# Row sums of an attention layer through sums made by GpSimd, and one weight load moved late

## Chip, core and metric

One core of one Trainium2 chip. The metric is the time of one execution on the device in microseconds (us). Three runs of the kernel before gave 2127.99, 2128.00 and 2128.39 us, a median of 2128.0 us.

## What is computed

Four layers with residuals on x of 8 x 256 x 512 in fp32. The change touches the second of them and the weights of the third:

```
# layer 0: attention, 16 heads of 16; layer 1: attention, 8 heads of 32, q = k = v:
q = xt @ Wq.T;  scores = scale * q q^T, masked;  attn = softmax(scores)
ctx = attn @ q;  out = ctx @ Wo.T
# layer 2: GRU over 256 steps
gi = x @ W_ih + b_ih;  gh = h @ W_hh + b_hh
r = sigmoid(i_r + h_r); z = sigmoid(i_z + h_z); n = tanh(i_n + r * h_n)
h = (1 - z) * n + z * h
# layer 3: pooling of blocks, a projection, a layer norm
```

## The kernel before

The first 1000 us are the two attention layers, written as one order of steps (`at_slot`, `PLAN`, `ORDER`) that all engines walk. A batch has 6 units of 4 heads: 0 to 3 of layer 0, 4 and 5 of layer 1. A unit has 4 slots, one for each block `kc` of 128 keys, so an iteration has 24 slots; slots 16 to 23 hold layer 1, and they treat the batch before the one whose layer 0 was in slots 0 to 15. TensorE's order in a slot is: two score matmuls (`score`, bank `ST`), two matmuls for row maxima (`max`, bank `MX`, of a unit 7 slots ahead), the products of probabilities and values of the slot before (`av`), every fourth slot a transpose of the maxima (`maxT`), two more `score`, two more `max`, and then what the slot has besides: `den` and `finish` (normalising) in slots 17 and 21 among others, `back` in 18, `values` in 19 and 22, `proj` of k1 in 20 and 21.

ScalarE turns each score bank into probabilities, `pr[:, kc % 2, i]` (L447), one of two buffers for each head `i`. In layer 1 `av` multiplies the same probabilities by a tile of ones as well: four matmuls into `DN` (L550) behind the four into `AV` (L547), for each `kc`. Four matmuls with 32 columns of weights each run side by side; an fp32 matmul has two records in the trace, so a group shows as x8. After the last `kc` ScalarE copies `AV` and then `DN` to `raw` and `rawd` (L455, L457), and `den` (L557) reads `rawd`.

GpSimd's order is: `split_row`, which takes a unit's transposed maxima in two parts (L336, L338) and issues two small DMAs into rows of Q (L347), in slots 17 and 21 among others; `back`, which adds layer 0's output to x^T (L363), in slot 18; and `proj` of k1, two products with the mask (L355), in slots 20 and 21. A score of a unit waits for those small DMAs.

SyncE's queue issues the other DMAs in order, waiting as it goes: the pieces of q and k out to DRAM, then back, stacked for the 3-term products. `preload` stands at the start, behind the stacks of batch 0, and loads among others `wihZ`, the update gate's input weights (1 MB); behind it in that queue stands the load of batch 1's input, `xin`. `preload_late` stands behind the stack of the last unit and loads `wih` (2 MB) over K0. The GRU begins with the products of `wihZ`. After two slots without `max` steps (the last iterations have none left to do) only the scores, `av` and `DN` remain in layer 1's slots; so it is for batches 6 and 7.

Of the kernel before, what the change touches and what calls it, by code (L numbers as in the profile page):

```python
# [3 lines left out]


def attention_layers(nc, xT, K0, ident, to_clear, cleared, preload, preload_late, xt_in, x, mask, wq0, wk0, wv0, b0, wq1, wo1, ident_in):

    fp32 = mybir.dt.float32
    f32r = mybir.dt.float32r
# [3 lines left out]
    P = 128  # L13
# [19 lines left out]
    with ExitStack() as ctx:  # L33
# [16 lines left out]
        ones = sb("ones", [P, 32])  # L50
        zero = sb("zero", [16, P])
        sel = sb("sel", [P, 4])
        Q0 = sb("Q0", [P, HEADS[0] // 2, T], f32r)
        K1 = sb("K1", [P, HEADS[1], T], f32r)
        Q1 = sb("Q1", [P, HEADS[1], T], f32r)
        SIDES = ("q0", "k0", "k1", "q1")
# [8 lines left out]
        nmp = sb("nmp", [16, 2, 2, P], f32r)  # L65
        ident_r = sb("ident_r", [P, P], f32r)
        pr = sb("pr", [P, 2, 4, T])
        raw = sb("raw", [P, T])
        rawd = sb("rawd", [P, T])
        rd = sb("rd", [P, 16])  # L70
# [14 lines left out]
        w0_in, weights, const, masks_in, masks_out, xT_in = (sem(n) for n in ("w0_in", "weights", "const", "masks_in", "masks_out", "xT_in"))  # L85
        mx_mm, mx_red, mxT_mm, nm_row, nm_split = (sem(n) for n in ("mx_mm", "mx_red", "mxT_mm", "nm_row", "nm_split"))
        st_mm, exped, av_mm, raw_ev, rawd_ev = (sem(n) for n in ("st_mm", "exped", "av_mm", "raw_ev", "rawd_ev"))
        den_mm, fin_mm, rden, yn = (sem(n) for n in ("den_mm", "fin_mm", "rden", "yn"))
        proj_mm, hi_ev, lo_ev, q1_ev = (sem(n) for n in ("proj_mm", "hi_ev", "lo_ev", "q1_ev"))
        v_mm, v_ev, back_mm, x1_sum, ctx_ev, out_mm, xT_sum, y0_added = (sem(n) for n in (  # L90
# [21 lines left out]
        def at_slot(s):  # L112

            w, kc = divmod(s, KC)
            (u, qb, o), = [(u, qb, OFF[u] + (1 if KC * u - LEAD + qb < 0 else 0))
                           for u in range(NU) for qb in range(KC) if (KC * u - LEAD + qb) % SLOTS == s]
            top = [("max", (u, qb, i), o) for i in range(4)]
            pw, pk = divmod((s - 1) % SLOTS, KC)
            st = [("score", (w, kc, i), OFF[w]) for i in range(4)]

            steps = [st[0], st[1], top[0], top[1], ("av", (pw, pk), OFF[pw] - (1 if s == 0 else 0))]
            if qb == 0:

                before = (u - 1) % NU
                t = KC * before - LEAD + KC
                steps.append(("maxT", (before,), OFF[before] + (1 if t < 0 else 0)))
            steps += [st[2], st[3], top[2], top[3]]
            if kc == 1:
                before = (w - 1) % NU
                o = OFF[before] - (1 if w == 0 else 0)  # L130
                if UNITS[before][0] == 1:
                    steps.append(("den", (before,), o))
                steps.append(("finish", (before,), o))
            extra = {1: [("proj", ("q0", 0), 1)], 2: [("proj", ("k0", 0), 1)],
                     3: [("proj", ("q0", 1), 1)], 4: [("proj", ("k0", 1), 1)],
                     6: [("back", (1, 0), -2), ("back", (1, 1), -2)], 7: [("out", (0,), -2)], 8: [("out", (1,), -2)],
                     9: [("values", (1, 0), -1)], 10: [("values", (1, 1), -1)],
                     18: [("back", (0, 0), 0), ("back", (0, 1), 0)],
                     19: [("values", (0, 0), 1)], 20: [("proj", ("k1", 0), 0)], 21: [("proj", ("k1", 1), 0)],
                     22: [("values", (0, 1), 1)]}  # L140
            return steps + extra.get(s, [])
# [7 lines left out]
        for name, a, b in ORDER:  # L149
            kinds = [name]  # L150
            if name in ("back", "values"):
                kinds.append((name, a[0]))
            if name == "av" and a[1] == KC - 1:
                kinds.append("raw")
                if UNITS[a[0]][0] == 1:
                    kinds.append("rawd")
            for k in kinds:
                totals[k] = totals.get(k, 0) + 1
                number[k, a, b] = totals[k]

        def wait(eng, signal, kind, a, b, per=1):
            n = number.get((kind, a, b))
# [157 lines left out]
        def _(pool):  # L320
# [28 lines left out]
            def proj(b, bank, s, m):  # L349
                if s == "k1":  # L350
# [3 lines left out]
                    for half in (hi, lo):  # L354
                        pool.tensor_tensor(half["q1"][:, m], half["k1"][:, m].bitcast(fp32), mbc[:], ALU.mult).then_inc(q1_ev, 1)  # L355

            def back(b, bank, L, m):
                if L == 0 and m == 0:
                    if b == 0:
                        pool.wait_ge(xT_in, 16)  # L360
                    wait(pool, yn, "finish", (LAST0,), b)
                    o = xT[:, :, :, b]
                    pool.tensor_tensor(o, o, yT[0][:], ALU.add).then_inc(y0_added, 1)  # L363
            pool.wait_ge(const, 48 + CONST)
            Walk(pool).run(dict(maxT=split_row, proj=proj, back=back))

        @block.vector
        def _(dve):
# [72 lines left out]
        def _(act):  # L441
            def score(b, bank, w, kc, i):
                n = number["score", (w, kc, i), b]

                wait_count(act, av_mm, number["av", (w, kc), b] - 2)
                act.wait_ge(st_mm, n)
                act.activation(pr[:, kc % 2, i], ST[n % 3][:, :], ACT.Exp, scale=SCALE[UNITS[w][0]]).then_inc(exped, 1)  # L447

            def av(b, bank, w, kc):
                if kc != KC - 1:  # L450
                    return

                wait_count(act, fin_mm, number["raw", (w, kc), b] - 1)
                wait(act, av_mm, "av", (w, kc), b)
                act.copy(raw[:], AV[:, :]).then_inc(raw_ev, 1)  # L455
                if UNITS[w][0] == 1:
                    act.copy(rawd[:], DN[:, :]).then_inc(rawd_ev, 1)  # L457

            def max_row(b, bank, u):
# [26 lines left out]
            def back(b, bank, L, m):  # L486
                if L == 1:
                    wait(act, back_mm, "back", (1, m), b)
                    act.copy(ctxs[:, m], bank[:, :]).then_inc(ctx_ev, 1)
            Walk(act).run({"score": score, "av": av, "maxT": max_row, "proj": proj, "values": values, "back": back})  # L490

        @block.tensor
        def _(pe):
# [39 lines left out]
            def av(b, bank, w, kc):  # L533

                L, g = UNITS[w]
                if kc == 0:

                    wait_count(pe, raw_ev, number["raw", (w, KC - 1), b] - 1)
                    if L == 1:
                        wait_count(pe, rawd_ev, number["rawd", (w, KC - 1), b] - 1)  # L540
                    wait(pe, v_ev, "values", (L, 1), b)
                wait(pe, exped, "score", (w, kc, 3), b)
                for i in range(4):
                    h = 4 * g + i
                    r = slice(32 * i, 32 * i + (17 if L == 0 else 32))
                    v = va[:, kc, h, :] if L == 0 else vb[:, kc, 32 * h:32 * h + 32]
                    last = pe.matmul(AV[r, :], v, pr[:, kc % 2, i, :], start=kc == 0, stop=kc == KC - 1)  # L547
                if L == 1:
                    for i in range(4):
                        last = pe.matmul(DN[32 * i:32 * i + 32, :], ones[:], pr[:, kc % 2, i, :], start=kc == 0, stop=kc == KC - 1)  # L550
                last.then_inc(av_mm, 1)

            def den(b, bank, u):
                wait(pe, rawd_ev, "rawd", (u, KC - 1), b)
                walk.clear()
                for qb in range(KC):
                    last = pe.matmul(bank[:, 4 * qb:4 * qb + 4], rawd[:, tok(qb)], sel[:], start=True, stop=True)  # L557
                last.then_inc(den_mm, 1)
# [44 lines left out]
            def out_(b, bank, m):  # L603
                wait(pe, ctx_ev, ("back", 1), (1, 1), b)
                walk.clear()
                for h in range(2):
                    for k in range(2):
# [2 lines left out]

            pe.wait_ge(w0_in, 48)
            walk = Walk(pe)
            walk.run({"max": max_, "maxT": max_t, "score": score, "av": av, "den": den, "finish": finish, "proj": proj,
                      "values": values, "back": back, "out": out_})

def recurrent_and_last_layer(nc, xT, kept, loaded, w_hh, wk, wo, rowc, cols, out):
# [531 lines left out]
def build(nc, d, out):  # L1148
# [4 lines left out]
    with ExitStack() as ctx:  # L1153
        def sb(name, shape, dt=fp32):
# [3 lines left out]

        place = nc.sbuf_base
        K0 = sb("K0", [P, 8, 512], f32r)  # L1160
        kept = dict(wihZ=sb("wihZ", [P, C, D]), identz=sb("identz", [P, P]), bT=sb("bT", [P, 2, 3 * C]), bz=sb("bz", [P, 2, D]),
                    h_in=sb("h_in", [P, C, B]), bn=sb("bn", [P, D]), wih=nc.alloc_sbuf_tensor_at("wih", [P, C, 2 * D], fp32, offset=place))
        loaded = {n: ctx.enter_context(nc.semaphore(f"loaded_{n}")) for n in ("small", "wihZ", "wih", "cleared")}

        def preload(sp):
            w_ih = d["w_ih"]
            sp.dma_start(kept["wihZ"][:], w_ih[:, :, D:2 * D]).then_inc(loaded["wihZ"], 16)
            sp.dma_start(kept["bT"][:, 0], d["b_ih"]).then_inc(loaded["small"], 16)
            sp.dma_start(kept["bT"][:, 1], d["b_hh"]).then_inc(loaded["small"], 16)
            for j in range(2):  # L1170
# [5 lines left out]

        def preload_late(sp):
            w_ih = d["w_ih"]
            for i, g in enumerate((0, 2)):
                sp.dma_start(kept["wih"][:, :, D * i:D * (i + 1)], w_ih[:, :, D * g:D * (g + 1)]).then_inc(loaded["wih"], 16)  # L1180
        attention_layers(nc, xT, K0, kept["identz"], kept["bn"], loaded["cleared"], preload, preload_late, *(d[n] for n in ATTENTION))
        recurrent_and_last_layer(nc, xT, kept, loaded, *(d[n] for n in RECURRENT), out)


# [24 lines left out]
```

## Time and profile before

| | |
|---|---|
| median of three runs | 2128.0 us |
| the profiled execution, its own time | 2128.24 us |
| its span, first to last instruction | 2126.4 us |
| TensorE busy | 1990.2 us |
| VectorE, ScalarE, GpSimd busy | 1167.4, 800.5, 330.5 us |
| mean granted TensorE clock | 0.957 of 2.4 GHz |

Read it by stage: to about 1000 us attention, then the GRU to about 2065 us, then the last layer. A busy share is a mean over stages; for the change the stage to read is layer 1's eight slots in each of eight batches, and there the timelines of TensorE, GpSimd and ScalarE side by side.

### The profile page before, as it was taken

The page shows a single profiled execution, that of the slowest core. Times are in us where ns is not written, and L with a number is a line of the kernel's source. Part 1 is how long each engine was busy: PE and PEld are TensorE (multiplying, and loading weights), DVE is VectorE, ACT ScalarE, POOL GpSimd, SP SyncE. Part 2 cuts the span into 40 slices and gives each one's busy share as a digit, 9 for nine tenths or more (in the row PEclk, how much of TensorE's full clock was granted, in tenths as well). Part 3 has the DMA queues.
Part 4 walks back from the last instruction along what each step waited for, and adds up shares of the span by engine and source line. Part 5 has one row for each costly group of instructions (what it writes and reads, how often), then busy time and mean ns, then how long its engine had stood idle before and what let it go on. Part 6 is the DMA issues. An engine that isn't in the chain of part 4 may idle for free. (4 is left out here: it accounts for less than half of the span.)

```text
span 2126.4 us, 78437 instructions
## 1 busy us (share of the span) xinstructions
PE 1990.2 (94%) x34228; PEld 1302.4 (61%) x34228; DVE 1167.4 (55%) x3601; ACT 800.5 (38%) x2131; POOL 330.5 (16%) x787
## 2 busy tenths in 40 slices
PE   5788999999999999988999999999999999999887
PEld 2333444444444444444888887888878888788755
DVE  3536666666667576541355555555555555555546
ACT  0435555555555565623222222222222222222224
POOL 0021212112121112110111111111111111111103
PEclk7788999999999999978999999999999999999995
DMA  4525252524243433041100000000000000000002
GB/s 132 186 75 165 61 163 60 157 72 150 81 140 90 126 104 94 24 139 53 55 4 4 4 4 4 4 4 4 4 4 4 4 4 4 4 4 4 4 3 79
DMA packets 55408, 121.27 MB, mean 57 GB/s; under 512 B 11351, under 2 KB 11991, under 8 KB 51472
## 3 DMA queue, kind: packets, MB, share of 16 engines
q1 hardware_dynamic: 51992, 115.43, 18.0%
q8 instruction: 269, 4.41, 0.8%
q0 software_dynamic: 3072, 0.82, 0.2%
q14 instruction: 75, 0.61, 0.1%
HBM read 77.55 MB, written 37.85 MB: 54 GB/s over the span
## 5 line engine op out<-in xcount | busy, mean ns | idle before, releaser
L391 DVE TENSOR_REDUCE mx<-MX 128x1 f32<-128x512 f32 x768 | 486.2, 684 | 216.9 <-PE MX L511 216.4
L842 PE MATMUL gate<-whh,state 128*8 128x128 f32 x16384 | 495.3, 273 | 28.3 <-DVE state L776 28.3
L842 PEld LDWEIGHTS gate<-whh,state 128*8 128x8 f32 x16384 | 421.4, 90 | 134.8 <-DVE state L776 109.8
L447 ACT ACTIVATE pr<-ST 128x512 f32<-128x512 f32 x768 | 412.2, 600 | 176.8 <-PE ST L531 175.8
L511 PE MATMUL MX<-K,Q 51*128 51x512 f32 (+1 forms) x768 | 250.4, 474 | 25.4 <-DMA Q<-d_rows 18.4
L842 PE MATMUL pg<-whh,state 128*8 128x128 f32 x8192 | 270.6, 273 | 0.0
L756 DVE STREAM_TRANSPOSE trn<-gate 128x128 f32<-128x128 f32 x256 | 81.1, 317 | 328.5 <-PE gate L842 328.5
L531 PE MATMUL ST<-Q,K 53*128 53x512 f32 (+1 forms) x768 | 244.2, 489 | 14.7 <-ACT pr L447 11.9
L802 ACT ACTIVATE rg<-pre 128x32 f32<-128x32 f32 x256 | 58.7, 229 | 482.9 <-DVE pre L758 482.9
L531 PEld LDWEIGHTS ST<-Q,K 53*128 53x128 f32 (+1 forms) x768 | 100.0, 188 | 215.3 <-ACT pr L447 119.3
L842 PEld LDWEIGHTS pg<-whh,state 128*8 128x8 f32 x8192 | 223.9, 90 | 0.0
L730 POOL TENSOR_TENSOR xT<-xT,state 128x32 f32<-128x32 f32 x256 | 65.0, 254 | 867.7 <-DVE state L779 867.7
L511 PEld LDWEIGHTS MX<-K,Q 51*128 51x128 f32 (+1 forms) x768 | 110.6, 195 | 123.2 <-DVE mx L391 47.0
L807 ACT ACTIVATE by<-trn 128x16 f32<-128x16 f32 x512 | 111.4, 218 | 137.1 <-DVE trn L777 136.5
L828 PE MATMUL pg<-xT,wih 128*128 128x256 f32 x512 | 150.0, 409 | 0.0
L547 PE MATMUL AV<-pr,va 128*17 128x512 f32 x1024 | 138.0, 611 | 1.3 <-ACT pr L447 1.2
L336 POOL TENSOR_TENSOR nmp<-nm,zero 16x128 fp32r<-16x128 f32 x48 | 21.5, 447 | 633.5 <-ACT nm L463 633.5
L804 ACT ACTIVATE plus<-pre 128x32 f32<-128x32 f32 x256 | 59.2, 231 | 142.9 <-DVE pre L766 142.9
L828 PEld LDWEIGHTS pg<-xT,wih 128*128 128x128 f32 x512 | 85.1, 189 | 38.2 <-issue 32.6
L851 PE MATMUL pg<-giZ,identz 128*8 128x128 f32 x2048 | 102.9, 273 | 0.0
L855 PE MATMUL gate<-bn,ones_b 128*8 128x128 f32 x2048 | 102.9, 273 | 0.0
L779 DVE TENSOR_TENSOR_SCAN state<-by,plus 128x32 f32<-128x32 f32 x256 | 57.6, 225 | 72.7 <-ACT by L807 72.7
(156 smaller groups left out, 1974.6 us busy)
## 6 DMA issues: line engine op xcount, KB each, us to landing
d_q<-hi_q SPq DMA_DIRECT2D x32, 256.0 KB
d_q<-lo_q SPq DMA_DIRECT2D x32, 256.0 KB
d_k<-hi_k SPq DMA_DIRECT2D x32, 256.0 KB
d_k<-lo_k SPq DMA_DIRECT2D x32, 256.0 KB
K<-d_k SPq DMA_DIRECT2D x64, 128.0 KB
Q<-d_q SPq DMA_DIRECT2D x64, 128.0 KB
K<-d_k SPq DMA_DIRECT2D x16, 512.0 KB
Q<-d_q SPq DMA_DIRECT2D x16, 512.0 KB
```

The source lines that it names most:

```text
L391: dve.reduce_max(mx[:, u, col:col + 1], bank[:, :], AX.X).then_inc(mx_red, 1)
L447: act.activation(pr[:, kc % 2, i], ST[n % 3][:, :], ACT.Exp, scale=SCALE[UNITS[w][0]]).then_inc(exped, 1)
L511: pe.matmul(bank[:, :], Q[r, h, tok(qb)], K[r, h, :], start=True, stop=True).then_inc(mx_mm, 1)
L531: pe.matmul(ST[n % 3][:, :], K[r, h, tok(kc)], Q[r, h, :], start=True, stop=True).then_inc(st_mm, 1)
L547: last = pe.matmul(AV[r, :], v, pr[:, kc % 2, i, :], start=kc == 0, stop=kc == KC - 1)
L730: pool.tensor_tensor(xT[:, :, t, :], xT[:, :, t, :], state[:, (t + 1) % 2, :, :, 1], ALU.add).then_inc(s_acc, 1)
L756: dve.transpose(trn[:, R, :], psR[:, 0:P]).then_inc(s_tr, 1)
L807: a.activation(by[:, half(z), :, 1], tr[Z][:, half(z)], ACT.Sigmoid).then_inc(s_z[z], 1)
L828: last = pe.matmul(gb[i % 2][:, 0:TG * B], wih[:, n, (m if m < C else m - C) * P:(m + 1 if m < C else m - C + 1) * P], xT[:, n, TG * blk:T ...
L842: last = pe.matmul(bank[32 * j:32 * j + B, 0:P], state[:, q, c, :, 1], whh[:, c, o:o + P], start=first, stop=done)
L851: pe.matmul(psZ[t % 2][32 * j:32 * j + B, 0:P], identz[:, B * (t % TZ):B * (t % TZ) + B], giZ[:, t // TZ % RZ, P * j:P * (j + 1)], start=T ...
L855: pe.matmul(psN[32 * j:32 * j + B, 0:P], ones_b[:], bn[:, P * j:P * (j + 1)], start=True, stop=False)
```

## The change

In layer 1 GpSimd adds the probabilities of two key blocks, `pr2[:, i] = pr[:, 0, i] + pr[:, 1, i]` (step `sum`, at the end of the slots with odd `kc`), and TensorE multiplies `pr2` by the ones in a step of its own, `dn`, at the end of the slots with even `kc`: two groups for a unit in place of four. ScalarE may write a probability buffer again when its sum has been taken, and copies `DN` at the `dn` step. `pr2` takes 8 KB of each partition; to make room, `wihZ` is laid over Q0 and loaded in `preload_late`, ahead of `wih`.

```
--- before.py
+++ after.py
+        pr2 = sb("pr2", [P, 4, T])
...
             steps += [st[2], st[3], top[2], top[3]]
+            if UNITS[w][0] == 1 and kc % 2 == 1:
+                steps += [("sum", (w, kc // 2, i), OFF[w]) for i in range(4)]
+            if kc % 2 == 0:
+                of = w if kc > 0 else (w - 1) % NU
+                if UNITS[of][0] == 1:
+                    steps.append(("dn", (of, 0 if kc > 0 else 1), OFF[of] - (1 if kc == 0 and w == 0 else 0)))
...
+            def sum_(b, bank, w, p, i):
+                wait_count(pool, dn_mm, number["dn", (w, p), b] - 1)
+                wait(pool, exped, "score", (w, 2 * p + 1, i), b)
+                pool.tensor_tensor(pr2[:, i], pr[:, 0, i], pr[:, 1, i], ALU.add).then_inc(pr_sum, 1)
...
                 wait_count(act, av_mm, number["av", (w, kc), b] - 2)
+                wait_count(act, pr_sum, sums_before[(w, kc, i), b])
...
                 act.copy(raw[:], AV[:, :]).then_inc(raw_ev, 1)
-                if UNITS[w][0] == 1:
+            def dn(b, bank, w, p):
+                if p == 1:
+                    wait(act, dn_mm, "dn", (w, p), b)
                     act.copy(rawd[:], DN[:, :]).then_inc(rawd_ev, 1)
...
-                if L == 1:
-                    for i in range(4):
-                        last = pe.matmul(DN[32 * i:32 * i + 32, :], ones[:], pr[:, kc % 2, i, :], start=kc == 0, stop=kc == KC - 1)
                 last.then_inc(av_mm, 1)
+            def dn(b, bank, w, p):
+                if p == 0:
+                    wait_count(pe, rawd_ev, number["rawd", (w, 1), b] - 1)
+                wait(pe, pr_sum, "sum", (w, p, 3), b)
+                for i in range(4):
+                    last = pe.matmul(DN[32 * i:32 * i + 32, :], ones[:], pr2[:, i, :], start=p == 0, stop=p == 1)
+                last.then_inc(dn_mm, 1)
...
         K0 = sb("K0", [P, 8, 512], f32r)
-        kept = dict(wihZ=sb("wihZ", [P, C, D]), ...
+        Q0 = sb("Q0", [P, 8, 512], f32r)
+        kept = dict(wihZ=nc.alloc_sbuf_tensor_at("wihZ", [P, C, D], fp32, offset=place + 4 * 8 * 512), ...
         def preload(sp):
-            w_ih = d["w_ih"]
-            sp.dma_start(kept["wihZ"][:], w_ih[:, :, D:2 * D]).then_inc(loaded["wihZ"], 16)
...
         def preload_late(sp):
             w_ih = d["w_ih"]
+            sp.dma_start(kept["wihZ"][:], w_ih[:, :, D:2 * D]).then_inc(loaded["wihZ"], 16)
```

## Rows read from the trace of the kernel before

**Rows 1.** The page: span of the profiled execution.

```profile
span 2126.4 us, 78437 instructions
```

**Rows 2.** Groups by line and form, 0 to 1050 us: busy us, mean ns.

```profile
L447 ACT ACTIVATE pr<-ST 128x512 f32<-128x512 f32 x768 | 412.2, 600 | 176.8 <-PE ST L531 175.8 <-issue 0.2
...
L550 PE MATMUL DN<-pr,ones 128*32 128x512 f32 x512 | 66.7, 592 | 0.0
...
L355 POOL TENSOR_TENSOR hi_q<-hi_k,mbc 128x512 fp32r<-128x512 f32 x16 | 20.4, 1276 | 130.7 <-issue 116.8 <-DVE lo_k L425 14.0
```

**Rows 3.** Busy time in layer 1's slots, batch 3, then 7; PEclk is third from last.

```profile
566.43:610.17 43.74, 42.41 (x246) 18.63 (x244) 24.32 (x42) 21.41 (x43) 11.85 (x13) 1.00 0.22 59
...
960.32:989.31 28.99, 25.92 (x169) 9.26 (x168) 1.06 (x3) 15.92 (x31) 1.84 (x4) 0.98 0.01 2
```

**Rows 4.** Timeline of TensorE, layer 1 of batch 3: start us, us, engine, line.

```profile
566.43 1.07 PE L547 MATMUL AV<-pr,vb 128*32 128x512 f32 x8
567.32 1.04 PE L550 MATMUL DN<-pr,ones 128*32 128x512 f32 x8
568.17 0.38 PE L518 MATMUL MX<-identz,mx 128*16 128x128 f32 x2
...
574.39 0.65 PE L600 MATMUL MX<-identz,yT 128*128 128x128 f32 x4
...
585.57 1.99 PE L576 MATMUL MX<-x,w 128*128 128x512 f32 x4
...
598.79 1.99 PE L586 MATMUL MX<-w,xin 128*128 128x256 f32 x8
```

**Rows 5.** Timeline of GpSimd in the same stretch.

```profile
568.95 0.45 POOL L336 TENSOR_TENSOR nmp<-nm,zero 16x128 fp32r<-16x128 f32 x1 [12.45 <-ACT nm L463]
...
569.87 1.00 POOL L347 DMA_DIRECT2D Q<-nmp  x2
571.68 2.96 POOL L363 TENSOR_TENSOR xT<-xT,yT 128x1024 f32<-128x1024 f32 x1 [0.81 <-DVE yT L414]
589.04 1.28 POOL L355 TENSOR_TENSOR hi_q<-hi_k,mbc 128x512 fp32r<-128x512 f32 x1 [14.39 <-issue]
...
591.51 0.45 POOL L336 TENSOR_TENSOR nmp<-nm,zero 16x128 fp32r<-16x128 f32 x1
...
592.43 1.21 POOL L347 DMA_DIRECT2D Q<-nmp  x2
```

**Rows 6.** Timeline of TensorE in batch 0, layer 0, around a wait.

```profile
110.57 1.05 PE L547 MATMUL AV<-pr,va 128*17 128x512 f32 x8
...
113.28 1.05 PE L547 MATMUL AV<-pr,va 128*17 128x512 f32 x8
...
117.48 0.50 PE L531 MATMUL ST<-Q,K 53*128 53x512 f32 x2 [2.71 <-issue]
117.91 1.78 PE L547 MATMUL AV<-pr,va 128*17 128x512 f32 x8
...
121.88 1.91 PE L547 MATMUL AV<-pr,va 128*17 128x512 f32 x8
```

**Rows 7.** TensorE in stretches there: us, busy (x), PEclk, DMA share, GB/s.

```profile
118.00:122.00 4.00, 3.68 (x16) 0.51 0.40 108
122.00:126.00 4.00, 4.00 (x20) 0.63 0.40 103
```

**Rows 8.** Timeline of TensorE: the wait for batch 1's input, and the tail.

```profile
76.55 3.78 PE L576 MATMUL MX<-xin,w 128*128 128x512 f32 x4 [10.54 <-DMA xin<-in_x_dram]
...
903.32 1.88 PE L576 MATMUL MX<-x,w 128*128 128x512 f32 x4
...
948.48 1.22 PE L511 MATMUL MX<-K,Q 97*128 97x512 f32 x2 [4.32 <-DMA Q<-d_rows]
```

**Rows 9.** DMA issues: size, us to landing. Then all engines, 60 to 80 us.

```profile
wihZ<-in_w_ih_dram SPq DMA_DIRECT2D x1, 1024.0 KB, 17.5
...
60.00:80.00 20.00, 9.46 (x25) 3.47 (x24) 4.85 (x8) 3.52 (x7) 1.97 (x4) 0.50 0.82 315
```

More of the change, by code:

```diff
@@ L3, with attention_layers @@
 from contextlib import ExitStack
-def attention_layers(nc, xT, K0, ident, to_clear, cleared, preload, preload_late, xt_in, x, mask, wq0, wk0, wv0, b0, wq1, wo1, ident_in):
+def attention_layers(nc, xT, K0, Q0, ident, to_clear, cleared, preload, preload_late, xt_in, x, mask, wq0, wk0, wv0, b0, wq1, wo1, ident_in):
     fp32 = mybir.dt.float32
@@ L52, in attention_layers @@
         sel = sb("sel", [P, 4])
-        Q0 = sb("Q0", [P, HEADS[0] // 2, T], f32r)
         K1 = sb("K1", [P, HEADS[1], T], f32r)
@@ L87, in attention_layers @@
         st_mm, exped, av_mm, raw_ev, rawd_ev = (sem(n) for n in ("st_mm", "exped", "av_mm", "raw_ev", "rawd_ev"))
+        pr_sum, dn_mm = sem("pr_sum"), sem("dn_mm")
         den_mm, fin_mm, rden, yn = (sem(n) for n in ("den_mm", "fin_mm", "rden", "yn"))
@@ L154, in attention_layers @@
                 kinds.append("raw")
-                if UNITS[a[0]][0] == 1:
-                    kinds.append("rawd")
+            if name == "dn" and a[1] == 1:
+                kinds.append("rawd")
             for k in kinds:
@@ L159, in attention_layers @@
                 number[k, a, b] = totals[k]
+        sums_of, sums_before = {}, {}
+        for name, a, b in ORDER:
+            if name == "sum":
+                sums_of[a[2]] = number["sum", a, b]
+            elif name == "score":
+                sums_before[a, b] = sums_of.get(a[2], 0)
         def wait(eng, signal, kind, a, b, per=1):
@@ L364, in _ @@
             pool.wait_ge(const, 48 + CONST)
-            Walk(pool).run(dict(maxT=split_row, proj=proj, back=back))
+            Walk(pool).run({"maxT": split_row, "proj": proj, "back": back, "sum": sum_})
         @block.vector
@@ L489, in back @@
                     act.copy(ctxs[:, m], bank[:, :]).then_inc(ctx_ev, 1)
-            Walk(act).run({"score": score, "av": av, "maxT": max_row, "proj": proj, "values": values, "back": back})
+            Walk(act).run({"score": score, "av": av, "dn": dn, "maxT": max_row, "proj": proj, "values": values, "back": back})
         @block.tensor
@@ L538, in av @@
                     wait_count(pe, raw_ev, number["raw", (w, KC - 1), b] - 1)
-                    if L == 1:
-                        wait_count(pe, rawd_ev, number["rawd", (w, KC - 1), b] - 1)
                     wait(pe, v_ev, "values", (L, 1), b)
@@ L547, in av @@
                     last = pe.matmul(AV[r, :], v, pr[:, kc % 2, i, :], start=kc == 0, stop=kc == KC - 1)
-                if L == 1:
-                    for i in range(4):
-                        last = pe.matmul(DN[32 * i:32 * i + 32, :], ones[:], pr[:, kc % 2, i, :], start=kc == 0, stop=kc == KC - 1)
                 last.then_inc(av_mm, 1)
+            def dn(b, bank, w, p):
[5 more added lines that the diff above has]
+                last.then_inc(dn_mm, 1)
             def den(b, bank, u):
-                wait(pe, rawd_ev, "rawd", (u, KC - 1), b)
+                wait(pe, rawd_ev, "rawd", (u, 1), b)
                 walk.clear()
@@ L612, in _ @@
             walk = Walk(pe)
-            walk.run({"max": max_, "maxT": max_t, "score": score, "av": av, "den": den, "finish": finish, "proj": proj,
+            walk.run({"max": max_, "maxT": max_t, "score": score, "av": av, "dn": dn, "den": den, "finish": finish, "proj": proj,
                       "values": values, "back": back, "out": out_})
@@ L1160, in build @@
         K0 = sb("K0", [P, 8, 512], f32r)
-        kept = dict(wihZ=sb("wihZ", [P, C, D]), identz=sb("identz", [P, P]), bT=sb("bT", [P, 2, 3 * C]), bz=sb("bz", [P, 2, D]),
+        Q0 = sb("Q0", [P, 8, 512], f32r)
+        kept = dict(wihZ=nc.alloc_sbuf_tensor_at("wihZ", [P, C, D], fp32, offset=place + 4 * 8 * 512), identz=sb("identz", [P, P]), bT=sb("bT", [P, 2, 3 * C]), bz=sb("bz", [P, 2, D]),
                     h_in=sb("h_in", [P, C, B]), bn=sb("bn", [P, D]), wih=nc.alloc_sbuf_tensor_at("wih", [P, C, 2 * D], fp32, offset=place))
@@ L1178, in preload_late @@
             w_ih = d["w_ih"]
+            sp.dma_start(kept["wihZ"][:], w_ih[:, :, D:2 * D]).then_inc(loaded["wihZ"], 16)
             for i, g in enumerate((0, 2)):
                 sp.dma_start(kept["wih"][:, :, D * i:D * (i + 1)], w_ih[:, :, D * g:D * (g + 1)]).then_inc(loaded["wih"], 16)
-        attention_layers(nc, xT, K0, kept["identz"], kept["bn"], loaded["cleared"], preload, preload_late, *(d[n] for n in ATTENTION))
+        attention_layers(nc, xT, K0, Q0, kept["identz"], kept["bn"], loaded["cleared"], preload, preload_late, *(d[n] for n in ATTENTION))
         recurrent_and_last_layer(nc, xT, kept, loaded, *(d[n] for n in RECURRENT), out)
```

## The prediction

> **What bounds the kernel now.** I read the stage table first, then the timelines of the engines side by side in layer 1's slots. The execution's own time is 2128.24 us, 1.84 above its span [rows 1] and 0.24 above the median of the runs; the sum below is made against 2128.24. In layer 1's eight slots of batch 3 TensorE is busy 42.41 of 43.74 us at full clock, ScalarE 21.41, VectorE 24.32, GpSimd 11.85 [rows 3]: TensorE's order is the bound, and whatever it issues less is gained, unless something else comes late. Six batches (0 to 5) repeat this pattern to the hundredth. In batches 6 and 7 the row maxima are done, and the eight slots take 29 us with TensorE busy 25.92 [rows 3]: there it already waits a little for ScalarE.
>
> **What is removed.** The 64 groups of four DN matmuls take 66.7 us together, 1.04 each with their overlapping ends [rows 2]; in the order of issue such a group takes from 567.32 to 568.17, 0.85 us, where a transpose follows [rows 4], and a bit more before a score. I take 0.93. Half of them go: 4 in a section (a batch's eight slots), so 3.7 us a section and 30 us in all. That would be the whole effect if nobody waited for the sums.
>
> **What is added on GpSimd.** Sixteen adds of 128x512 a section. The trace has the same operation and shape on this engine, the products with the mask: 1276 ns each [rows 2], and two of them from 589.04 to 591.51, so 1.24 us from start to start [rows 5]. Sixteen are 20 us; with the 11.85 that are there GpSimd is busy 32 of 44 us. It has the time in total. The question is the order: TensorE's `dn` stands one slot after the sums and blocks its queue, and behind it stand the next scores, the maxima, and all of ScalarE's and VectorE's work. So I walk the four `dn` of a section in the clock of batch 3.
>
> First `dn` (slots 17 and 18). TensorE's `maxT` moves from 568.17 to 567.32, the DN group ahead of it being gone [rows 4]. GpSimd's split follows it, from 568.95 to 568.10, and its two DMA issues end at 570.87 - 0.85 = 570.0 [rows 5]. They stand ahead of the sums in GpSimd's queue. Four sums of 1.24 then end at 575.0. TensorE, two DN groups lighter, is through its slot 18 at 574.39 - 1.8 = 572.6 [rows 4]; VectorE's maxima hold it some 0.2 more, as now. It waits 2.3 us, then issues the group.
>
> Second `dn` (19 and 20). The 2.96 us add of layer 0's output [rows 5] now queues behind the sums, 575.0 to 578.0, and only then come the next four, each behind its own probabilities; they end at about 583.2. TensorE reaches `dn` at about 584.9: covered, by 1.7 us. After it the projection of k1 starts at 585.84 against 585.57 [rows 4], so up to here the change has lost 0.3 us.
>
> Third `dn` (21 and 22). Ahead of the sums stand the two products with the mask and a split whose DMA issues end at 592.43 + 1.21 = 593.64 [rows 5], now 593.9. The sums end at 598.9. TensorE's place for `dn` is 598.79 [rows 4], less two groups, plus 0.3: 597.2. It waits 1.7 us.
>
> Fourth `dn` (23 and 0). The second pair of mask products has queued behind those sums and ends at 601.4; the sums end at 607.9 and TensorE arrives at about 607.5: 0.4 us.
>
> A section: 3.7 us of DN saved; 1.2 us of small waits that go (0.3 before the second transposes, 0.9 where ScalarE's copies of AV and DN held the scores); 4.5 us of new waits. Net -0.4 us, and six sections -2.4. ScalarE's own waits for the sums (an exponential is 600 ns [rows 2], and its buffer comes free 1 to 3 us later than now) lie inside TensorE's waits.
>
> **Sections without maxima.** In batch 6 the same walk, with shorter slots and so less cover, gives waits of 2.8 and 1.5 us at the first two `dn`, and the projection of k1 at 903.32 [rows 8] comes 4.2 us later. From it hangs a chain of DMAs (pieces out, stack in, twice) at whose end TensorE stands waiting at 948.48 [rows 8], so the 4.2 us go through to the end, while TensorE's own further delay is taken up by that wait. In batch 7 the walk gives waits of 2.8, 1.0 and 2.5 us and others small, against 3.7 saved and ScalarE waits that vanish: +2.0 us. Its last `rawd` copy now waits for the last sum.
>
> **The granted clock.** A wait of TensorE costs more than itself if the clock falls. After a wait of 2.71 us at 117.48 the next AV groups take 1.78 and 1.91 us in place of 1.05 [rows 6], and the granted clock is at its lower level, 1.2 GHz, for most of the next eight (means 0.51 and 0.63 [rows 7]). A slot there takes 121.88 - 117.91 = 3.97 us against 113.28 - 110.57 = 2.71 before [rows 6]; over nearly two slots that is about 2 us lost. Where TensorE is the bound, as in the six sections, it may be up to 3.4. The first wait of a section (2.3 us) is near that size: I take a fall for each of six. The third (1.7 us) is smaller: a fall in two of six. Eight falls at 2 us are 16 us. Batches 6 and 7 have waits of 2.8: one fall each ahead of what counts, 4 us. Bounds: none at all, 0; sixteen at 3.4, 54 us.
>
> The Trainium skill (TensorE: Matmul & The Clock Gate, Why this matters for your kernels) ties the fall to idle gaps longer than any of these waits. By that rule these 20 us would be nothing and the sum would end at 2129 us; the row of 117.48 speaks against it, a gap of 2.71 us sufficing there. It is the first rival below.
>
> **The late load.** At the start TensorE waits 10.54 us for batch 1's `xin` [rows 8], which is queued behind 4 MB of x^T and the 1 MB of `wihZ`, in a stretch where the DMA engines move 315 GB/s at a busy share of 0.82, so 384 GB/s while busy [rows 9]. The 1.05 MB less are 2.7 us at that rate; everything after hangs from TensorE, so it stays. Bounds 0 and 3.3 (at 315). At the end `wihZ` is issued at about 943, behind the last stack and ahead of `wih`; the GRU needs it at 1002. It took 17.5 us to land in a full queue [rows 9]: hidden, with 40 us to spare. What it delays is `wih`, needed 7 us later still. The DMAs of the row maxima near 952 share the engines with it: 0 to 2 us, I take 0.
>
> **Sum.** -2.7 (load) -2.4 (six sections) +16 (their clock) +4.2 (batch 6's projection) +2.0 (batch 7) +4 (clock there) = +21. 2128.24 + 21 = 2149.
>
> **Rivals.**
> (A) The clock holds: waits of 1.7 to 2.8 us are too short or too spread to make it fall. For: waits of about 1 us with full slots around them leave it alone in every batch. Against: rows 6 and 7. Then the sum is +1.0: 2129, with 2124 to 2134 from the bounds.
> (B) The other side: the sums come in time, and the change does what it says. TensorE loses the 30 us and no `dn` waits. The point from which this decides is an add of about 0.7 us: four in the 2.8 us between 570.0 and 572.8; for the third `dn` 0.8 us would do. Then a section gives 3.7 + 1.2 = 4.9, six give 29, the last two some 3 each, the load 2.7: 2128 - 38 = 2090; with adds near 1 us it would be about 2110. For it: a total of GpSimd's time that fits. Against: products of exactly this shape, at a mean of 1276 ns [rows 2].
> (C) The adds are slower than the products, from contention with VectorE (which is busy 24 of 44 us): at 1.5 us each the three waits grow by 1 us each, and the second is just covered: 18 us more in six sections, and more falls: 2170. Against: the products ran beside VectorE's maxima at 1.28.
> That the change doesn't do what it says is excluded as far as the DN groups go: half of them are not issued.
>
> **Chances.** The forecast 0.58 (2138 to 2166 its own range), A 0.22, B 0.14, C 0.06. A difference of 0.2%, 4.3 us, is about what a measurement of this kernel can tell from no change. Within it lies most of A (0.17), the rest of A splits to slower; so faster 0.15, same 0.17, slower 0.68. The range leaves out B and the upper tail: 2120 to 2168.
>
> **What would show it.** In the changed kernel's timeline: x8 groups of L550's kind halve to 32; ahead of the first `dn` of a section TensorE idle for about 2.3 us, ahead of the third 1.7, released by GpSimd; GpSimd's adds 1.24 us apart in fours behind the split; granted clock below 1.00 in layer 1's slots of the middle batches, where it is 1.00 now [rows 3]; sections of about 43.3 us plus 2 for each fall; `xin` landing near 73.7 in place of 76.5; no wait for `wihZ`. If the waits are there and the clock stays at 1.00, A is right. If the adds take 0.7 us or the waits are absent, my walk or its durations are wrong, and it is B.

## The result and the profile after

The changed kernel took 2149.95 us in the median of five runs (2143.70 to 2158.27), against 2128.0 for the kernel before (2123.83 to 2131.63): 1.0108 times as long, 95% interval 1.0076 to 1.0140. The forecast was 2149, and slower. The profiled execution is one of 2149.95 us.

Its page: the span, the busy times and the slices.

```profile
span 2148.1 us, 78177 instructions
...
PE 1988.0 (93%) x33972; PEld 1300.6 (61%) x33972; DVE 1169.6 (54%) x3601; ACT 807.9 (38%) x2131; POOL 489.0 (23%) x915
...
PEclk7889999999999999977999999999999999999995
```

TensorE has 256 matmul records less and is hardly less busy (1988.0 against 1990.2 us), since more of its work now runs at the lower clock (the mean granted clock is 0.949, before 0.957). GpSimd has its 128 adds. The groups by line and form of the changed kernel, 0 to 1030 us, answering to [rows 2]:

```profile
L378 POOL TENSOR_TENSOR pr<-pr 128x512 f32<-128x512 f32 x128 | 159.3, 1277 | 32.3 <-ACT pr L471 31.9
...
L580 PE MATMUL DN<-pr,ones 128*32 128x512 f32 x256 | 37.9, 665 | 36.2 <-POOL pr L378 36.2
```

An add takes 1277 ns, the products with the mask in [rows 2] 1276. TensorE stood 36.2 us in total ahead of DN groups, released by GpSimd. The timeline of TensorE in layer 1 of batch 3, answering to [rows 4]:

```profile
567.41 1.07 PE L572 MATMUL AV<-pr,vb 128*32 128x512 f32 x8
568.30 0.38 PE L545 MATMUL MX<-identz,mx 128*16 128x128 f32 x2
...
576.11 1.32 PE L580 MATMUL DN<-pr,ones 128*32 128x512 f32 x8 [2.15 <-POOL pr L378]
577.36 1.97 PE L630 MATMUL MX<-identz,yT 128*128 128x128 f32 x8
...
587.57 1.07 PE L580 MATMUL DN<-pr,ones 128*32 128x512 f32 x8
588.57 1.98 PE L606 MATMUL MX<-x,w 128*128 128x512 f32 x4
...
601.79 1.06 PE L580 MATMUL DN<-pr,ones 128*32 128x512 f32 x8 [1.67 <-POOL pr L378]
...
611.09 1.06 PE L580 MATMUL DN<-pr,ones 128*32 128x512 f32 x8 [0.40 <-POOL pr L378]
...
616.57 1.98 PE L606 MATMUL MX<-xin,w 128*128 128x512 f32 x4 [0.40 <-DMA xin<-in_x_dram]
```

Four `dn`, with waits of 2.15, none, 1.67 and 0.40 us; foretold were 2.3, none, 1.7 and 0.4. GpSimd's timeline there, answering to [rows 5], shows what the first wait is made of: split, two DMA issues, four adds in 4.95 us, and the add of layer 0's output behind them.

```profile
569.07 0.45 POOL L353 TENSOR_TENSOR nmp<-nm,zero 16x128 fp32r<-16x128 f32 x1 [11.64 <-ACT nm L490]
569.60 0.45 POOL L355 TENSOR_TENSOR nmp<-nm,nmp 16x128 fp32r<-16x128 f32 x1
570.00 1.00 POOL L364 DMA_DIRECT2D Q<-nmp  x2
571.02 4.95 POOL L378 TENSOR_TENSOR pr<-pr 128x512 f32<-128x512 f32 x4
575.94 2.86 POOL L386 TENSOR_TENSOR xT<-xT,yT 128x1024 f32<-128x1024 f32 x1
```

The stage table (us, PE, PEld, DVE, ACT, POOL busy, granted clock, DMA share, GB/s), answering to [rows 3]: layer 1 of batches 3 and 2, and four microseconds around batch 3's first wait.

```profile
567.41:612.76 45.35, 40.96 (x215) 18.07 (x213) 24.56 (x41) 21.87 (x43) 31.56 (x29) 0.96 0.21 55
456.79:500.59 43.80, 39.43 (x215) 17.09 (x213) 24.43 (x41) 21.88 (x43) 31.64 (x29) 1.00 0.23 62
...
575.00:579.00 4.00, 2.89 (x17) 1.83 (x17) 0.70 (x2) 1.03 (x2) 3.79 (x2) 0.72 0.02 4
```

Where the clock stayed a section took 43.80 us, against 43.74 before; where it fell behind the first wait, 45.35. It fell there in four of six batches (0, 3, 4 and 5), at 1.3 to 1.55 us a fall.

Where the 21.7 us came from, by the same instruction in both timelines (time after minus time before):

| up to | before | after | added in this stretch |
|---|---|---|---|
| layer 1 of batch 0 begins | 236.09 | 230.63 | -5.5 |
| layer 1 of batch 6 begins | 889.69 | 896.65 | +12.4 |
| projection of k1 for batch 7 | 903.32 | 916.51 | +6.2 |
| first AV of layer 1, batch 7 | 960.32 | 975.60 | +2.1 |
| first matmul of the GRU | 1002.29 | 1023.87 | +6.3 |

Behind that the two run alike. Of the 12.4 us, 6.2 lie in layer 1's sections (5.9 of them in four falls of the clock) and 6.2 in the layer 0 slots between them, where the forecast had nothing. So a total within a microsecond of the forecast does not say that its terms are right; it owes something to luck, and the experiments go by the terms.

### The profile page after: what moved, and what is told of

Read it like the earlier page. It is cut to its first block and busy times, and to the rows that moved or that the text cites. A ratio compares the mean times of both kernels' runs of the same rounds, so it can differ in the third digit from the quotient of the medians.

```text
span 2148.1 us, 78177 instructions
## 1 busy us (share of the span) xinstructions
PE 1988.0 (93%) x33972; PEld 1300.6 (61%) x33972; DVE 1169.6 (54%) x3601; ACT 807.9 (38%) x2131; POOL 489.0 (23%) x915
## 5 line engine op out<-in xcount | busy, mean ns | idle before, releaser
L471 ACT ACTIVATE pr<-ST 128x512 f32<-128x512 f32 x768 | 416.6, 598 | 197.2 <-PE ST L558 152.1
L558 PE MATMUL ST<-Q,K 53*128 53x512 f32 (+1 forms) x768 | 248.6, 496 | 9.7 <-ACT pr L471 7.5
L378 POOL TENSOR_TENSOR pr<-pr 128x512 f32<-128x512 f32 x128 | 159.3, 1277 | 32.3 <-ACT pr L471 31.9
```

Source lines behind the costliest of these rows:

```text
L378: pool.tensor_tensor(pr2[:, i], pr[:, 0, i], pr[:, 1, i], ALU.add).then_inc(pr_sum, 1)
L558: pe.matmul(ST[n % 3][:, :], K[r, h, tok(kc)], Q[r, h, :], start=True, stop=True).then_inc(st_mm, 1)
```

## The experiments

All kernels were timed beside the kernel before, whose medians in the three groups of runs were 2130.18 (first four kernels), 2128.84 (next four) and 2127.26 us (last two). A ratio is to the kernel before in the same group of runs; where two kernels of different groups are set against each other by their medians, up to 3 us of the difference can be the groups'.

**1. The late load alone.** The kernel before with the two places of the load changed (and `wihZ` laid over Q0 for it) and nothing else.

```
-            sp.dma_start(kept["wihZ"][:], w_ih[:, :, D:2 * D]).then_inc(loaded["wihZ"], 16)   # in preload
+            sp.dma_start(kept["wihZ"][:], w_ih[:, :, D:2 * D]).then_inc(loaded["wihZ"], 16)   # in preload_late
```

> Only the second part of the change: wihZ laid over Q0 and loaded behind the last stack, everything else as before. Theory (the late load gives a little at the start and costs a little in the tail): xin of batch 1 lands 1.6 us earlier, as in the changed kernel (74.93 against 76.55), and the wait of 2.71 us at 117.48 shrinks as there, so layer 1 of batch 0 begins 3 to 5.5 us earlier; in the tail the scores of batch 7 wait 1.3 us for the DMAs of the row maxima, behind 3 MB in place of 2. Sum 2124 to 2127 us. Rival (the late load is part of the loss): above 2131 us.

Measured: 2128.55 us, ratio 0.9998 (0.9982 to 1.0014), no difference. The rows of its TensorE timeline that bear on it:

```profile
74.64 3.65 PE L575 MATMUL MX<-xin,w 128*128 128x512 f32 x4 [8.17 <-DMA xin<-in_x_dram]
...
959.22 1.22 PE L530 MATMUL ST<-Q,K 99*128 99x512 f32 x2 [1.05 <-DMA Q<-nmp]
```

`xin` comes 1.9 us earlier than in [rows 8], but layer 1 of batch 0 begins at 237.28, against 236.09 before and 230.63 in the changed kernel. The early microseconds don't last: batch 2's `xin` is waited for 8.26 us here, 3.96 before. The scores of batch 7 wait 1.05 us for the row maxima's DMAs, which the kernel before does not do, and the stretch from batch 6's layer 1 to the GRU is 114.8 us against 112.6. I expected 2124 to 2127, 1 to 4 us under before. The median is 1.6 under that of the runs beside it, and the interval goes from 3.8 us less to 3.0 more: too wide to show or exclude so small a gain. In the profiled execution it did not come, and the rival's loss, above 2131, did not come either.

**2. Half the groups, no sums.** With the late load of 1. The kernel leaves out the DN groups of the even key blocks, and so half of each denominator.

```
-                if L == 1:
+                if L == 1 and kc % 2 == 1:
                     for i in range(4):
-                        last = pe.matmul(DN[...], ones[:], pr[:, kc % 2, i, :], start=kc == 0, stop=kc == KC - 1)
+                        last = pe.matmul(DN[...], ones[:], pr[:, kc % 2, i, :], start=kc == 1, stop=kc == KC - 1)
```

> The late load and no sums at all: the DN groups of the even key blocks are left out (so the denominators of layer 1 are only those of the odd blocks), the others stay where they were, behind AV. What half the groups are worth if nobody waits for anything. Theory (TensorE's order is the bound): a section of 43.74 us falls to about 39.5, in total 30 to 34 us less than before, 2092 to 2098 us. Rival (VectorE's maxima or ScalarE's exponentials are next in line and take the gain): sections above 41.5 us, total above 2110 us.

Measured: 2117.79 us, ratio 0.9939 (0.9917 to 0.9962), 12 us less, not 30 to 34. A section fell to 40.33 us, near the theory's 39.5, and still the total went the rival's way, though not by the rival's cause (VectorE or ScalarE next in line). TensorE's timeline tells where it went:

```profile
613.08 3.25 PE L575 MATMUL MX<-xin,w 128*128 128x512 f32 x4 [1.57 <-DMA xin<-in_x_dram]
```

It waits for the next batch's input, and the matmuls behind take 3.25 us in place of 1.98: the clock has fallen. From the projection of k1 (slot 20) to this one (slot 1 of the next iteration) it is 27.9 to 28.5 us in this kernel, 28.0 to 28.5 in the kernel before, 28.0 to 28.6 in the changed one, in each batch from 1 on. SyncE's queue explains it: k1's pieces go out, then q1's, the stack waits for their landing, and `xin` is issued behind the stack. In the kernel before, in batch 2, where the projection of k1 stands at 475.26 and the next batch's input is used at 503.52:

```profile
478.67 0.53 SPq L252 DMA_DIRECT2D d_k<-hi_k  x1
...
481.86 0.93 SPq L252 DMA_DIRECT2D d_q<-lo_q  x1
493.17 1.15 SPq L264 DMA_DIRECT2D K<-d_k  x2
...
496.73 0.61 SPq L222 DMA_DIRECT2D xin<-in_x_dram  x1
```

What TensorE saves in those slots it then waits for.

**3. `dn` half a slot later.**

```
-            if kc % 2 == 0:
-                of = w if kc > 0 else (w - 1) % NU       # step at the end of the slot
...
+            if kc % 2 == 1:
+                of = w if kc > 1 else (w - 1) % NU       # step behind av, ahead of maxT and score 2
...
```

> The changed kernel with each dn half a slot later: behind av of the next slot, ahead of its last two scores, in place of the end of the slot before. Same instructions, same sums, one position in the order. Theory (the loss is TensorE's blocked queue at dn, and the clock that falls with it): the waits of 2.15 and 1.67 us go, clock 1.00 in the six sections, sections about 39.5 us, total 2090 to 2100 us. Rival 1 (ScalarE's waits for the sums, 42.0 us in total in the changed kernel, are on the path themselves): sections stay above 42 us, total 2115 to 2140 us. Rival 2 (GpSimd has no time for the sums anyway): the waits move to the new place, total 2140 us or more.

Measured: 2134.10 us, ratio 1.0005 (0.9988 to 1.0022): 16 us better than the changed kernel by the medians, no better than before. By the two ratios it is 22 us. Its layer 1 of batch 3 (stage table), and its last `dn` with the end of the DMA chain (TensorE's timeline):

```profile
566.45:606.64 40.19, 38.50 (x206) 17.50 (x205) 24.90 (x43) 21.30 (x42) 31.55 (x29) 1.00 0.20 55
```

```profile
607.50 1.05 PE L580 MATMUL DN<-pr,ones 128*32 128x512 f32 x8
...
611.72 1.98 PE L606 MATMUL MX<-xin,w 128*128 128x512 f32 x4 [0.70 <-DMA xin<-in_x_dram]
```

In the six sections the waits at `dn` are gone and the clock is at 1.00. A section takes 40.2 us where 39.5 was expected, but it now ends ahead of the fourth `dn` (607.50); with that group, some 0.9 us, it is 41.1. Short waits for ScalarE (0.31, 0.36 and 0.57 us) stand in its timeline. So the blocked queue is shown, and rival 1 holds for about 1.2 us of a section. But the chain stands at 27.7 to 28.6 us again, and the total of 2090 to 2100 was missed for that and for the tail: from batch 6's layer 1 to the GRU it takes 122.0 us, 9 more than before, because without maxima there is too little between a sum and its use.

**4. Adds of half the size.**

```
+            pool.memset(pr2[:], 1.0)               # once, at the start
...
-                pool.tensor_tensor(pr2[:, i], pr[:, 0, i], pr[:, 1, i], ALU.add).then_inc(pr_sum, 1)
+                pool.tensor_tensor(pr2[:, i, 0:T // 2], pr[:, 0, i, 0:T // 2], pr[:, 1, i, 0:T // 2], ALU.add).then_inc(pr_sum, 1)
```

> The changed kernel with each of the 128 adds over half the columns (128x256; the other half of pr2 holds ones, so layer 1's denominators are wrong for half of the queries); waits, positions and all else as in the changed kernel. Theory (the four adds of 1.24 us behind the split set the end of the wait): an add every 0.65 us, 2.4 us less ahead of every dn, so waits of 0 in place of 2.15 and 1.67, total 2090 to 2100 us. Rival (the wait is in the chain of signals or in the split itself): waits above 1 us remain, total above 2120 us.

Measured: 2121.16 us, ratio 0.9968 (0.9952 to 0.9984). The first and third `dn` of batch 3, and the add in GpSimd's timeline:

```profile
576.21 1.06 PE L581 MATMUL DN<-pr,ones 128*32 128x512 f32 x8 [0.21 <-POOL pr L379]
...
598.64 1.07 PE L581 MATMUL DN<-pr,ones 128*32 128x512 f32 x8
...
615.27 3.63 PE L607 MATMUL MX<-xin,w 128*128 128x512 f32 x4 [2.70 <-DMA xin<-in_x_dram]
```

```profile
573.28 2.78 POOL L379 TENSOR_TENSOR pr<-pr 128x256 f32<-128x256 f32 x4
```

With four adds in 2.78 us the waits are 0.21 and none, and a section takes 39.4 us: GpSimd's time behind the split is what TensorE waited for. The point from which it decides, an add of about 0.7 us, is met. The totals of this kernel's theory (2090 to 2100) and of rival B of the prediction (2090) are not: the wait for `xin` has grown to 2.70 us, and behind it the clock falls (four matmuls in 3.63 us, against 1.98 in kernel 3). From the input to the projection of k1 it is then 81.8 to 82.4 us in batches 3 to 7, while kernel 7, which has as many DN groups there and no wait for `xin`, has 80.3 or 80.4. So the chain takes what the wait lasts and what the clock costs behind it.

**5. Work put into the wait.**

```
+                if p == 0:
+                    for fill in range(2):
+                        for i in range(4):
+                            pe.matmul(DN[32 * i:32 * i + 32, :], ones[:], w1[:, 0].rearrange("p k c -> p (k c)"), start=True, stop=True)
                 wait(pe, pr_sum, "sum", (w, p, 3), b)
```

> The changed kernel with two groups of four matmuls of constants (ones by the layer's weights, into the DN bank before its first real product) ahead of the wait of each first and third dn: some 1.8 us of work put into waits of 2.15 and 1.67 us; nothing else moves. Theory (the clock falls because TensorE is idle in those waits, and costs about 1.5 us a fall in a section of 43.8): granted clock 1.00 in all six sections, each 43.8 to 44.0 us, the stretch from batch input to the projection of k1 at 82.3 in place of 84.2, total 2136 to 2142 us. Rival (the longer stretches come from the dn waits themselves, and the clock is only their mark): sections and stretches as they are, total 2148 us or more.

Measured: 2139.95 us, ratio 1.0054 (1.0038 to 1.0069), 10 us better than the changed kernel with more work in it. TensorE's timeline at batch 3's first `dn`, and its stage table over that section and around that wait:

```profile
568.76 1.92 PE L581 MATMUL DN<-w,ones 128*32 128x512 f32 x16
570.92 1.07 PE L584 MATMUL DN<-pr,ones 128*32 128x512 f32 x8 [0.23 <-POOL pr L378]
```

```profile
562.30:606.01 43.71, 42.92 (x247) 17.92 (x245) 24.43 (x41) 21.86 (x43) 31.64 (x29) 1.00 0.21 57
569.00:573.00 4.00, 3.77 (x33) 1.50 (x26) 1.48 (x3) 1.28 (x3) 4.00 (x3) 1.00 0.00 0
```

All six sections are at clock 1.00 and 43.7 us: together 6.4 us of the 10. From batch input to the projection of k1 it is 82.6 us in three batches (82.3 expected), against 84.2 in the changed kernel. In the last two it is 83.9 and 84.9: there the clock fell behind a wait for `xin`, outside the filled places.

**6. Later `dn`, and `xin` loaded early.** The edit of 3, and:

```
                 for side in ("k1", "q1"):
                     pieces(b, side, m)
+                if m == 0:
+                    load_in(b + 2)
                 for w in units_of(1, m):
                     stack(b, w)
...
                     preload(sp)
-                load_in(it + 2)
+                    load_in(1)              # only in the first iteration
```

> The kernel with dn half a slot later, and in SyncE's queue the load of the next input batch moved ahead of the stack of unit 4 (behind its pieces). Theory (from the projection of k1 to the next batch's first projection a chain of DMAs sets the end, 28.0 to 28.6 us in every kernel so far, whatever TensorE saves there; it ends with the load of xin behind the stack): that stretch falls to about 24.6 us, the bare work of TensorE, no wait for xin, a batch takes 106.7 in place of 110.2 us, total about 2130 - 6 x 1.7 to 3.5 = 2107 to 2118 us. Rival (the chain is held by its transfers, not by its place in the queue, or the score waits for sums take over): 28 us stay, total 2125 us or more.

Measured: 2116.98 us, ratio 0.9941 (0.9918 to 0.9965). No wait for `xin` from batch 2 on; the stretch from the projection of k1 is 27.2 us. The total is in the expected range, the stretch is not: I had put TensorE's bare work there at 24.6, wrongly. Of the four DN groups that the kernel before has in that stretch two are left in kernel 7: 28.0 less 1.7 is 26.3, and kernel 7 shows just that. Kernel 6 has three there, since each `dn` stands later, and the third is the 0.9 us more.

**7. Half the groups, no sums, early `xin`.** The edit of 2 and the early load of 6.

> The kernel with half the DN groups left out (denominators of layer 1 from the odd key blocks alone) and no sums, with the same early load of xin. Theory (half the groups were worth 12 us instead of 30 only since the chain to xin took the rest): the stretch from the projection of k1 to the next batch's first one at 24.3 to 26.5 us, no clock fall behind it, total 2096 to 2104 us. Rival (layer 0's slots are bound by something else): 2114 us or more.

Measured: 2097.10 us, ratio 0.9849 (0.9825 to 0.9873), as expected; the stretch is 26.3 us and no clock falls behind it. With the chain out of the way the missing groups show their worth.

**8. The best version.** As 6, with the direct DN products of before in batches 6 and 7, and no sums there.

```
+        DIRECT = lambda b: b >= B - 2
         ORDER = [(name, a, it + o) for it in range(-1, B + 2) for name, a, o in PLAN if there(it + o)
+                 and not (name in ("sum", "dn") and DIRECT(it + o))]
...
+                if L == 1 and DIRECT(b):       # in av
+                    for i in range(4):
+                        last = pe.matmul(DN[32 * i:32 * i + 32, :], ones[:], pr[:, kc % 2, i, :], start=kc == 0, stop=kc == KC - 1)
...
```

> As the kernel with later dn and early xin, and in the last two batches, whose layer 1 has no maxima to run beside the sums, the direct DN products of before (no sums there). Theory: the tail behind the start of batch 6's layer 1 falls from 122.0 us to about 114.8, which is the tail of the kernel with the late load alone; total 7 us below the kernel without this, 2100 to 2111 us, faster than both the kernel before and the changed one. Rival (the tail is set by the late load and the DMA chain, not by the sums): no difference between the two.

Measured: 2101.97 us, ratio 0.9874 (0.9851 to 0.9897), 27 us faster than the kernel before and 48 faster than the changed one. The tail is 111.4 us against 123.0 in kernel 6, so the rival of this kernel is refuted; 7 us less were expected, and it is 11.6 there and 15 in the total. On its page TensorE is 26 us less busy than on the page of before (1990.2).

```profile
span 2095.7 us, 78241 instructions
...
PE 1964.6 (94%) x34036; PEld 1294.7 (62%) x34036; DVE 1168.6 (56%) x3601; ACT 803.0 (38%) x2131; POOL 448.2 (21%) x883
```

**9. The kernel before with the early `xin`.** The early load of 6 on the kernel before.

> The kernel before with the early load of xin and nothing else. Theory (before the change TensorE's own work from the projection of k1 to the next batch's first projection, 28.0 us, just equals the chain of DMAs, with waits for xin of 0 to 0.44 us): a batch takes 110.0 us in place of 110.0 to 110.3, total within 0.2% of before. Rival (the early load is worth something by itself, and the best version owes its gain to it): 2122 us or less.

Measured: 2119.13 us, ratio 0.9958 (0.9938 to 0.9978). The theory missed, the rival was right: it is worth 8 us by itself. The batches from 2 on did as expected (110.0 us each). In the profiled execution the gain is largest where I had not looked, at batch 2's input: the timeline of TensorE has

```profile
165.97 1.98 PE L578 MATMUL MX<-xin,w 128*128 128x512 f32 x4
```

without a wait, 20.0 us behind the projection of k1, where before it was 27.7 us, with a wait of 3.96 and the lower clock. That execution is the fastest of its ten (2114.08 us), though, and in kernels 6, 7, 8 and 10, with the same early load, the stretch is 25.8, 25.8, 21.7 and 25.8 us, always without the wait, at mean clocks of 0.57 to 0.79. So the place of the 8 us is only in part shown; their size is. Of the best version's 27 us some 8 are the early load's alone. The rest, some 17 to 18 us, comes with the sums and their later place: from layer 1 of batch 0 to that of batch 6 it is 637.2 us in the best version and 652.7 in this kernel.

**10. The changed kernel with the early `xin`.**

> The changed kernel with the early load of xin and nothing else. Theory (the changed kernel's waits at its third and fourth dn, 1.67 and 0.40 us, fill nearly all that the missing DN groups free behind the projection of k1): that stretch at 27.5 to 28.0 us in place of 28.0 to 28.6, the xin waits gone and with them the clock falls behind them in layer 0 (two in the profiled run), the falls at the first dn still there, total 2139 to 2146 us. Rival (the chain of DMAs alone hides what the change gains): that stretch below 26.5 us, total below 2132 us.

Measured: 2140.34 us, ratio 1.0053 (1.0032 to 1.0075). The total is as expected, and 10 us under the changed kernel. The chain's place is 27.5 us where the clock stays, and the `dn` waits of its batch 3 are

```profile
586.46 1.07 PE L582 MATMUL DN<-pr,ones 128*32 128x512 f32 x8
...
600.68 1.07 PE L582 MATMUL DN<-pr,ones 128*32 128x512 f32 x8 [1.67 <-POOL pr L380]
601.68 3.58 PE L618 MATMUL MX<-w,xin 128*128 128x256 f32 x8
...
611.56 1.06 PE L582 MATMUL DN<-pr,ones 128*32 128x512 f32 x8 [0.29 <-POOL pr L380]
```

So in the changed kernel the third and fourth waits alone would have eaten all but half a microsecond of what the groups freed; the DMA chain would have taken it anyway. The row at 601.68 shows what the expectation did not have: in this batch the clock held behind the first wait and fell behind the third, of 1.67 us (3.58 us for matmuls that take 1.99 in [rows 4]). So it did in batch 1. Behind the first wait it fell in batches 0 and 5 only.

## Why the prediction came out, and where it did not

**The walk of the four `dn`** held to 0.2 us each. That half a slot decides is shown by 3, that it is GpSimd's time by 4. Net of a section: +0.1 us where -0.4 was foretold, of the same size as nothing.

**The clock.** The mechanism is shown by 5: with the waits filled with useless work the clock stayed at 1.00 in all six sections, and the kernel was 10 us faster. Its size was put too high per fall (2 us; 1.55 measured in a section), its count too high at the first wait (four of six, not six) and at the third (none, not two). Against 16 us foretold stand 5.9 us in the sections. Falls of which the forecast knew nothing stand beside them: two in layer 0, behind waits for `xin` of 0.60 and 0.54 us at 279.75 and 392.24, shortly after the fourth `dn`; the mean clock in the four microseconds from there is 0.57 both times. With the small waits for `xin` they make the other 6.2 us. The errors nearly cancelled, by luck. The first rival, that the clock holds, is refuted: the granted clock was 0.72 in the four microseconds from 575, behind a wait of 2.15 us. The Trainium skill's rule (TensorE: Matmul & The Clock Gate, Why this matters for your kernels), which puts the fall behind longer gaps, does not agree with that row.

**The step that failed is the first one**, "whatever it issues less is gained, unless something else comes late": nothing late was named, and with it fall the 30 us and rival B's 2090. That the section is TensorE's is right only up to the projection of k1. From there to the next batch's input a DMA chain of 28 us was running just as long as TensorE's own work, and a busy share of 97% does not show it; a wait of 0.23 or 0.44 us for `xin` now and then did. Kernel 2 gives 12 us for half the groups, and with the chain moved 7 gives 22 below kernel 9. The 30 us was too high even so: 0.93 us for each of 32 groups, while a section without its four is 3.4 us shorter, and behind the start of batch 6's layer 1 the missing groups give 3.8 us (111.0 in kernel 2 against 114.8 in kernel 1), not twice 3.7.

**The late load.** The term of -2.7 us is not borne out, though the interval of 1 does not exclude it. In its profiled execution `xin` landed 1.9 us earlier, and layer 1 of batch 0 still began 1.2 us later than before: "so it stays" is the step that did not hold. In the changed kernel `xin` landed 1.6 us earlier, not 2.7. That the changed kernel stands at -5.5 us there belongs to its profiled execution: in the profiles of kernels 1 to 5, which up to that point issue the same work on TensorE, it begins between 230.2 and 239.9. The 0 to 2 us for the row maxima's DMAs, taken as 0, was 1.3 (a wait at 971.03, and 1.05 in kernel 1).

**The tail.** The projection of k1 in batch 6's layer 1 (that for batch 7) came 6.2 us later, the sum foretold (4.2 of waits and 2 of clock), but from other parts: the waits at its first two `dn` were 2.57 and 0.45 us, not 2.8 and 1.5, and the clock (mean 0.83 up to there, 1.00 before) cost more than 2. The 6.2 us went through the DMA chain undiminished. Batch 7 was put at +4 and gave +6.3; its waits at `dn` were 2.58, none, 0.70 and 1.89 us, and the mean clock in its section was 0.84:

```profile
975.60:1010.72 35.12, 26.76 (x137) 8.44 (x136) 1.07 (x3) 17.94 (x33) 21.73 (x20) 0.84 0.01 1
```

One fall was charged, and the clock was low longer. Kernels 6 and 8 show what the sums cost in these two batches: 11.6 us between their tails.

Not tried: sums in another order on GpSimd (ahead of the split), and a second `pr2`, for which there is no room. What sets the scatter at the start stays open.

## What to carry to other kernels

Work given to an idle engine costs the busy one its latency, not its time: walk the receiving engine's queue in its order, with what already stands there, up to the instruction that blocks. Before counting a saving as gained, look for the chain that runs beside the saved stretch and ends at the same point; an engine at 97% and a chain that is 0.2 us shorter look the same until one of them moves. And a wait that can't be removed is best moved to where something else covers it: half a slot was worth 16 us here, by the medians.

## What was not expected of the hardware

In the profiled execution of the changed kernel TensorE's clock fell behind waits of 2.06 to 2.16 us in four batches of six and did not in the other two, with the same instructions around them (0.96 and 1.00 over the sections); with two such waits filled it held in all six (kernel 5). In kernel 10 it fell behind the first wait in two batches and behind the third, of 1.67 us, in two others. Twice it also fell where a wait of 0.6 us for a DMA followed other short ones. What decides in which batch it falls is not shown. Runs of one kernel differ accordingly: the five of the changed kernel have mean clocks of 0.953, 0.951, 0.949, 0.946 and 0.945 with 2143.70, 2147.36, 2149.95, 2155.53 and 2158.27 us. And useless matmuls in a wait shortened a kernel by 10 us.
